# First input chunk on ScalarE's queue, its split taken from the normalised input, 64 keys in the second layer's first tile, and new orders on every engine, in an eight-core transformer kernel

## The chip, the cores and the metric

The kernel runs on eight cores of one Trainium2 chip. The time is in device microseconds (us) of the slowest of the eight cores, the median of several executions. A core has a matrix engine (TensorE, in profile rows PE for the products and PEld for the loading of their weights), VectorE (DVE), ScalarE (ACT), GpSimd (POOL) and SyncE (SP), which here only issues transfers. Each engine works through its own list of instructions in order and meets the others at semaphores. PSUM, into which TensorE writes, has eight banks of 512 float32 columns by 128 partitions.

## The reference

The input is x with 4 rows of 1024 tokens of 128 features. The result is the sum of the input and a gated attention, out of the same normalised input:

```
xn = layernorm(x)                                  # no gain, no bias
s  = attention(xn)                                 # 16 heads of 8, rope, causal in blocks of 32, @ Wout.T
g  = silu(transformer(xn))                         # two layers, below
out = x + s * g

# one layer of the transformer
h = shift_token(t)                                 # the upper 64 features come from the token before
q, k, v = split(h @ wqkv)                          # 8 heads of 64
q, k = l2norm(q) * qs, l2norm(k) * ks              # per head
q, k = rotary_xpos(q, k)
o = local_attention(q, k, v)                       # 64 queries against their window of 64 and the one before
t = t + o @ wo
h = layernorm(shift_token(t)) * lg + lb
a, b = split(h @ w1 + b1)                          # 341 each
t = t + (a * gelu(b)) @ w2 + b2
```

## The kernel before

Two cores share one row of 1024 tokens. Each computes 640 tokens, five tiles of 128 (`TILES`), since the two layers look back and the cores do not talk to each other: the first tiles hold tokens whose results are used by later tokens only. Features lie on the partitions and tokens along the free axis, so a projection takes a tile of tokens as weights and gives a tile of 128 tokens by 512 outputs.

**The stages.** `n_centre`, `n_square`, `n_variance`, `n_logarithm`, `n_inverse` and `n_scale` make the normalised input X, in three chunks of 128, 256 and 256 columns (`ICHUNKS`). `n_shift` (ScalarE) copies X into `R[0]` with its upper half moved by one token. `input_high` and `input_low` (VectorE) split `R[0]` into a high and a low part (`lsplit`); `wqkv_high` (ScalarE) and `wqkv_low` (VectorE) do the same with the weights, each third of them by itself. A projection of the two layers (`q_project:i`, `k_project:i`, `v_project:i`; `i` counts ten tiles, 0 to 4 in the first layer and 5 to 9 in the second) is then three products of 128x512: high by high, low by high, high by low.

Tiles 0 and 5 need only 64 and 32 queries (`NARROW`). For them `q_project` is two or four plain products that take `R` and the unsplit weights and place the heads' groups side by side on the partitions.

Behind the projections of a tile, ScalarE squares q and k (`q_square`, `k_square`), VectorE sums the squares (`q_sum`, `k_sum`) and multiplies by the rotary tables (`q_multiply`, `k_multiply`), GpSimd adds the two halves (`q_add`, `k_add`) and scales by the norm (`q_scale`, `k_scale`), TensorE transposes (`q_turn`, `k_turn`), ScalarE copies out (`q_copy`, `k_copy`). Then come `scores`, `maxima`, `subtract`, `p_turn`, `exps`, `values`, `normalise`, `o_turn`, `output` and `x_add`. The small attention's steps have names that begin with `a_`, those of the feed-forward part names that begin with `f_` (`f_centre`, `f_variance`, `f_ups`, `f_gate`, `f_hidden`, `f_down`, `f_add`), in three chunks to a layer. `tables` (GpSimd) makes the rotary tables, `warm:n` is a product of `mean_w` by itself whose result nobody reads.

**What sets the order.** Four tables of step names, `PE_STEPS`, `ACT_STEPS`, `DVE_STEPS` and `POOL_STEPS`, give each engine its instructions in order, and tables `B_...` give each step of TensorE its PSUM bank. `take(bank, ...)` (line 490 on) lets a step wait until the bank's readers of before are done. ScalarE loads a table when a step needs another set of functions (Ln and Exp in one, Gelu and Tanh in the other). SyncE issues all loads in one queue, in this order: `const`, chunk 0 of x, the q and k thirds of the first layer's weights, the vectors, the rotary tables, chunks 1 and 2 of x, the v third, the small attention's weights and the rest.

In the rows a product of TensorE stands as `ps<-weights,moving` with line 497 (a product) or 506 (a transpose); a float32 product makes two records, one with fp32r operands makes one. `ps<-mean_w` is a warm-up, `ps<-x_in,centre_w` is `n_centre`, `ps<-sq,mean_w` is `n_variance`, `ps<-wqkv,lsplit` is a projection from split operands, `ps<-wqkv_in,R` is a narrow `q_project`, `ps<-X,awt` is `a_project` or, with 32 columns, part of `a_values`, `ps<-hid,w` is `f_down`, `ps<-const,kr` is `k_turn`, `ps<-amask,ident_bf` begins `a_scores`.

## Time and profile before

| what | before |
|---|---|
| median of 3 runs | 140.41 us (140.02 to 140.51) |
| profiled execution | 140.66 us, with a span of 138.9 us on core 3, the slowest |
| spans of the eight cores | 134.9 to 138.9 us |
| TensorE busy | 126.8 us, 91% of the span (weight loads 103.5 us, 75%) |
| VectorE, ScalarE, GpSimd busy | 110.8 us (80%), 90.3 us (65%), 59.2 us (43%) |
| the chain of work that ended last | TensorE 75%, VectorE 8%, issue 5%, ScalarE 4%, GpSimd 3%, DMA 2% |

The span goes from the first to the last instruction of a core; the execution's own time is 1.8 us longer. Busy shares are means over the span, and the stages differ: in the first 20 us the transfers and the normalisation rule, behind them the engines. The granted clock of TensorE in a stretch is given as a share of full speed. All rows below come from this one execution, on core 3 where no other is named.

### The profile page before, as it was taken

To read this page: it belongs to the slowest core of one execution; us is meant where nothing else is said; L and a number is where in the kernel's file an instruction comes from. 1 tells how busy PE (TensorE), PEld (TensorE's weight loads), DVE (VectorE), ACT (ScalarE), POOL (GpSimd) and SP (SyncE) were. 2 spreads that over 40 slices of the span, in tenths; PEclk is the share of its full clock that TensorE was granted. 3 is DMA by queue.
4 is the path that set the end of the run, shared out by engine and by line. 5 is a ranking of instruction groups with operands and counts; after the bars stand their busy time and mean duration, and the time that the engine had idled before them with its cause. 6 is when DMAs were issued, how large, how long until landed. Compare 5 with 4: busy or idle time off the path is not lost.

```text
span 138.9 us, 4574 instructions; the slowest of 8 cores (134.9 to 138.9 us)
## 1 busy us (share of the span) xinstructions
PE 126.8 (91%) x1690; PEld 103.5 (75%) x1690; DVE 110.8 (80%) x252; ACT 90.3 (65%) x206; POOL 59.2 (43%) x67
## 2 busy tenths in 40 slices
PE   5695699998999999999998989999999999989970
PEld 5593478766887989798686858778789888967760
DVE  1063996999999799699898989999999756674683
ACT  3161965999683535695499679868645487269950
POOL 2045455999989960022128363447990000000000
PEclk9999969999999999999999999999999999999998
DMA  3799994051021020000000040004300000000001
GB/s 42 256 269 315 296 287 185 2 117 38 5 58 26 20 62 0 5 0 5 2 0 5 0 111 11 0 0 107 92 5 0 5 0 5 0 5 0 7 24 57
DMA packets 5621, 8.41 MB, mean 61 GB/s; under 512 B 608, under 2 KB 3040, under 8 KB 5600
## 3 DMA queue, kind: packets, MB, share of 16 engines
q1 hardware_dynamic: 5600, 8.12, 21.0%
q8 instruction: 14, 0.23, 0.6%
q14 instruction: 7, 0.06, 0.1%
HBM read 5.71 MB, written 0.28 MB: 43 GB/s over the span
## 4 chain that ended last, share of the span: by engine, by line
PE 75%; DVE 8%; issue 5%; ACT 4%; POOL 3%; DMA 2%; SPq 0%; DVEq 0%; ACTq 0%; POOLq 0%
PE ps L497 59%; PE ps L506 16%; DMA x_in<-in_xT 2%; DVE lsplit L1061 1%; DVE R L1179 1%; POOL kr L1275 1%; ACT gel L947 1%; DVE nt L1084 1%; POOL qr L1263 1%; DVE kcos L1095 1%; DVE ksin L1093 1%; POOL kr L1280 1%; DVE hid L1170 1%; DVE A_OUT L1195 1%; DVE vexp L1032 1%
## 5 line engine op out<-in xcount | busy, mean ns | idle before, releaser
L497 PE MATMUL ps<-wqkv,lsplit 128*128 128x512 f32 x84 | 25.2, 425 | 2.5 <-issue 1.7
L497 PEld LDWEIGHTS ps<-wqkv,lsplit 128*128 128x128 f32 x84 | 14.7, 192 | 6.5 <-issue 2.9
L1263 POOL TENSOR_TENSOR qr<-qcos,qsin 128x512 f32<-128x512 f32 (+2 forms) x10 | 11.4, 1144 | 13.4 <-DVE qcos L1074 13.4
L908 ACT ACTIVATE pT<-ps 128x512 f32<-128x512 f32 (+2 forms) x20 | 10.2, 546 | 8.7 <-PE ps L506 6.4
L1275 POOL TENSOR_TENSOR kr<-kcos,ksin 128x512 f32<-128x512 f32 x10 | 13.2, 1320 | 5.9 <-DVE kcos L1095 5.9
L497 PE MATMUL ps<-fh,w 128*128 128x256 f32 (+7 forms) x72 | 13.3, 328 | 0.1
L786 ACT ACT_TABLE_LOAD x10 | 12.8, 1283 | 0.9 <-PEq L1365 0.7
L1102 DVE TENSOR_REDUCE smax<-ps 128x4 f32<-128x512 f32 (+2 forms) x20 | 11.8, 615 | 0.7 <-PE ps L497 0.7
L1112 DVE TENSOR_TENSOR prob<-ps,smax 128x512 f32<-128x512 f32 (+2 forms) x20 | 11.8, 618 | 0.3
L497 PEld LDWEIGHTS ps<-fh,w 128*128 128x128 f32 (+1 forms) x72 | 10.3, 178 | 1.4 <-issue 0.5
L1269 POOL TENSOR_TENSOR qr<-qr,rnorm 128x512 f32<-128x512 f32 (+2 forms) x10 | 9.6, 957 | 3.3 <-ACT rnorm L876 3.3
L497 PE MATMUL ps<-oT,wo 128*128 128x128 f32 (+2 forms) x80 | 11.0, 280 | 0.0
L1280 POOL TENSOR_TENSOR kr<-kr,rnorm 128x512 f32<-128x512 f32 x10 | 10.4, 1045 | 1.0 <-ACT rnorm L876 0.8
L853 ACT ACTIVATE sq<-ps 128x512 f32<-128x512 f32 (+2 forms) x10 | 5.4, 541 | 8.1 <-PE ps L497 8.1
L497 PEld LDWEIGHTS ps<-oT,wo 128*128 128x128 f32 x80 | 9.9, 191 | 0.8 <-issue 0.4
L506 PE MATMUL ps<-const,prob 128*128 128x128 f32 x70 | 10.5, 278 | 0.0
L497 PE MATMUL ps<-V,pT 128*64 128x65 f32 (+1 forms) x160 | 10.3, 225 | 0.0
L497 PE MATMUL ps<-kT,qT 64*64 64x128 f32 (+1 forms) x288 | 9.4, 269 | 0.0
L497 PEld LDWEIGHTS ps<-VB,pT 128*64 128x64 f32 x128 | 8.1, 137 | 1.7 <-issue 1.6
L1254 POOL TENSOR_TENSOR kexp<-kR,const 128x512 f32<-128x512 f32 (+1 forms) x5 | 4.5, 911 | 10.8 <-PE ps L497 10.8
L497 PEld LDWEIGHTS ps<-V,pT 128*64 128x64 f32 (+1 forms) x160 | 8.9, 134 | 0.3 <-issue 0.3
L497 PE MATMUL ps<-VB,pT 128*64 128x65 f32 x128 | 9.1, 224 | 0.0
(117 smaller groups left out, 312.3 us busy)
## 6 DMA issues: line engine op xcount, KB each, us to landing
VB<-V SPq DMA_DIRECT2D x16, 130.0 KB, 2.3
wqkv_in<-in_wqkv SPq DMA_DIRECT2D x6, 256.0 KB, 7.4
w<-in_w SPq DMA_DIRECT2D x1, 682.0 KB, 11.1
arot<-in_arot SPq DMA_DIRECT2D x1, 640.0 KB, 9.8
wo<-in_wo SPq DMA_DIRECT2D x1, 512.0 KB, 13.6
...
```

The costliest lines, as they stand in the source:

```text
L497: return nc.tensor.matmul(out_, l, r, start=start, stop=stop, skip_group_check=True)
L506: return nc.tensor.matmul(out_, in_, unit, is_transpose=True, start=True, stop=True, skip_group_check=True)
L786: act.add_instruction(mybir.InstLoadActFuncSet(name=nc.get_next_instruction_name(), engine=mybir.EngineType.Activation, act_func_set_id=wh ...
L853: nc.scalar.activation(sq[:, 0, 0:q_width(i)], ps[:, B_Q[i], 0:q_width(i)], ACT.Square).then_inc(l_qsq, 1)
L908: nc.scalar.activation(pT[:, grp, 0:q_chunks(i) * P], ps[:, B_PT[n], 0:q_chunks(i) * P], ACT.Exp).then_inc(l_exp[grp], 1)
L1102: v.tensor_reduce(smax[:, i % 2, PAIRS * grp:PAIRS * grp + nc_], ps[:, B_S[2 * i + grp], 0:nc_ * P].rearrange("p (s k) -> p s k", s=nc_), ...
L1112: v.tensor_tensor(prob[:, i % 2, grp, 0:nc_ * P].rearrange("p (s k) -> p s k", s=nc_), ps[:, B_S[2 * i + grp], 0:nc_ * P].rearrange("p (s ...
L1254: g.tensor_tensor(kexp[:, t % 2, 0:n * P].rearrange("p (b h k) -> p b h k", b=n, h=INGRP), tile(kR, t)[:, P - w:P].rearrange("p (b k) -> p ...
L1263: g.tensor_tensor(qr[:, i % 2, 0:q_width(i)], qcos[:, 0:q_width(i)], qsin[:, 0:q_width(i)], ALU.add).then_inc(l_qadd, 1)
L1269: g.tensor_tensor(q, q, rnorm[:, i % 2, q_norms(i)].unsqueeze(2).broadcast_to([P, q_heads(i), HD]), ALU.mult).then_inc(l_qn, 1)
L1275: g.tensor_tensor(kr[:, i % 2, :], kcos[:], ksin[:], ALU.add).then_inc(l_kadd, 1)
L1280: g.tensor_tensor(hd(kr[:, i % 2, :]), hd(kr[:, i % 2, :]), rnorm[:, i % 2, HEADS:2 * HEADS].unsqueeze(2).broadcast_to([P, HEADS, HD]), AL ...
```

## The change

It has four parts.

1. **Chunk 0 of x** is issued by ScalarE, ahead of its first table load, and no longer by SyncE behind `const`.
2. **The split of chunk 0** is taken from X itself: `input_high:0` and `input_low:0` write two pieces of 64 partitions each, the upper one moved by one token, and no longer wait for `n_shift:0`. The zeros of the first token are written ahead of that, and `centre` (the matrix of `n_centre`) becomes a step of its own behind them.
3. **64 keys in tile 5.** Of the second layer's first tile only the last 64 keys are computed: `k_project:5` is two plain products of 64x256 from `R` and the unsplit weights, `k_turn:5` two transposes, and the steps between them work on 256 columns.
4. **Orders.** All four step tables and the bank tables are written anew, with 36 warm-ups in place of 19.

```diff
@@ SyncE, ScalarE
             sp.dma_start(const[:], a["const"]).then_inc(const_in, 16)
-            load_x(0)
             load_wqkv(0)
...
+            nc.scalar.dma_start(cols(x_in, ICHUNKS[0]), cols(a["xT"], ICHUNKS[0])).then_inc(x_loaded[0], 16)
             load_set(EXP_AND_LN)
@@ VectorE
                 v.memset(R[0][64:P, 0:1], 0.0)
+                for part in range(2):
+                    v.memset(lsplit[0][64:P, part, 0:1].bitcast(F32), 0.0)
...
+            def moved(t):
+                return [(t[0:64, 0:P], X[0:64, 0:P]), (t[64:P, 1:P], X[64:P, 0:P - 1])]
...
             def input_high(n):
                 L, c = n // NCH, n % NCH
+                if n == 0:
+                    dve.wait_ge(zeros_made, 1)
+                    dve.wait_ge(n_x, 1)
+                    last = [v.tensor_copy(hi, x) for hi, x in moved(lsplit[0][:, 0])][-1]
+                    last.then_inc(l_hi, 1)
+                    return
...
             def input_low(n):
                 dve.wait_ge(l_hi, n + 1)
+                if n == 0:
+                    last = [v.tensor_tensor(lo, x, hi.bitcast(F32), ALU.subtract) for (lo, x), (hi, _) in zip(
+                        moved(lsplit[0][:, 1]), moved(lsplit[0][:, 0]))][-1]
+                    last.then_inc(l_split, 1)
+                    return
@@ 64 keys
+        def k_rows(i):
+            return P // 2 if i == TILES else P
...
             def k_project(i):
                 take(B_K[i], (l_ksq, i + 1), (l_kmul, i + 1))
-                project(i, 1, B_K[i], l_k)
+                if i == TILES:
+                    L, w = i // TILES, k_width(i)
+                    pe.wait_ge(wqkv_loaded[3 * L + 1], 16)
+                    pe.wait_ge(f_x, NCH * (L - 1) + 1)
+                    for r in range(P // k_rows(i)):
+                        last = mm(ps[64 * r:64 * r + 64, B_K[i], 0:w], R[2 * L][:, P - k_rows(i):P],
+                                  wqkv_in[:, INNER + w * r:INNER + w * r + w])
+                    last.then_inc(l_k, 1)
+                else:
+                    project(i, 1, B_K[i], l_k)
...
-                for c in range(PAIRS):
+                for c in range(k_width(i) // P):
@@ PE_STEPS, where the second layer begins
-    a_scores:2 p_turn:8 a_out_turn:0 p_turn:9 f_down:0 f_centre:1 values:4 q_project:5 f_variance:1 k_project:5
-    q_project:6 a_turn:1 k_project:6 o_turn:4 f_ups:3 f_ups:4 output:4 f_ups:5 q_turn:5 f_centre:2 a_values:2
-    a_values:3 f_down:1 f_variance:2 k_turn:5 a_output:1 v_project:5 v_project:6 scores:5 q_project:7 k_turn:6
+    a_scores:2 output:3 a_turn:0 a_turn:1 f_down:0 f_centre:1 values:4 f_variance:1 q_project:5 q_project:6
+    k_project:5 k_project:6 o_turn:4 f_ups:3 f_ups:4 v_project:5 a_output:0 f_ups:5 k_turn:5 a_output:1 q_turn:5
+    output:4 f_down:1 a_values:2 f_centre:2 v_project:6 f_variance:2 scores:5 a_values:3 q_project:7 k_project:7
```

Other orders that change: VectorE does `wqkv_low:0` ahead of `n_scale:0`, and `k_sum:0` and `q_sum:0` ahead of `q_multiply:0` and `k_multiply:0`; TensorE does `v_project:0` ahead of `a_project:3` and no longer in the dense part, and a warm-up, `warm:33`, stands ahead of `scores:0`; GpSimd makes `tables:2` ahead of `q_add:0`, where it stood behind `q_scale:4`; on VectorE `f_add:1` stands ahead of `a_spread:2` and `a_spread:3`.

TensorE's list at the start of the program, before the change (lines of the kernel, product, its operands, shape and count):

```order
L497 MATMUL ps<-mean_w 128x128 x4
L497 MATMUL ps<-x_in,centre_w 128x128
L497 MATMUL ps<-mean_w 128x128
L497 MATMUL ps<-sq0,mean_w 128x128
L497 MATMUL ps<-mean_w 128x128 x14
L497 MATMUL ps<-wqkv,lsplit0 128x512 x3
L497 MATMUL ps<-wqkv_in,R0 64x256 x2
L497 MATMUL ps<-x_in,centre_w 128x256 x2
L497 MATMUL ps<-sq0,mean_w 128x256 x2
```

The same place now:

```order
L510 MATMUL ps<-mean_w 128x128 x5
L510 MATMUL ps<-x_in,centre_w 128x128
L510 MATMUL ps<-mean_w 128x128
L510 MATMUL ps<-sq0,mean_w 128x128
L510 MATMUL ps<-mean_w 128x128 x20
L510 MATMUL ps<-wqkv_in,R0 64x256 x2
L510 MATMUL ps<-mean_w 128x128
L510 MATMUL ps<-wqkv,lsplit0 128x512 x3
L510 MATMUL ps<-mean_w 128x128 x5
L510 MATMUL ps<-x_in,centre_w 128x256 x2
L510 MATMUL ps<-mean_w 128x128
L510 MATMUL ps<-sq0,mean_w 128x256 x2
```

Twenty warm-ups stand where fourteen stood, the narrow `q_project:0` has moved ahead of `k_project:0`, and warm-ups lie between the later steps of the normalisation.

ScalarE's list at the start, before the change (`R0<-X` is `n_shift:0`, `wqkv<-wqkv_in` are `wqkv_high:0` and `:1`):

```order
L786 ACT_TABLE_LOAD
L794 ACTIVATE sq0<-ps 128x128
L800 ACTIVATE sq0<-ps,floor 128x128
L805 ACTIVATE sq0<-sq0 128x128
L810 ACTIVATE R0<-X 64x128 x2
L829 ACTIVATE wqkv<-wqkv_in 128x512 x2
L853 ACTIVATE sq<-ps 128x256
L858 ACTIVATE sq<-ps 128x512
```

And now:

```order
L986 DMA x_in<-in_xT 128x128
L808 ACT_TABLE_LOAD
L816 ACTIVATE sq0<-ps 128x128
L822 ACTIVATE sq0<-ps,floor 128x128
L851 ACTIVATE wqkv<-wqkv_in 128x512 x2
L827 ACTIVATE sq0<-sq0 128x128
L832 ACTIVATE R0<-X 64x128 x2
L880 ACTIVATE sq<-ps 128x512
L875 ACTIVATE sq<-ps 128x256
```

The transfer is first of all, and the two weight halves have moved ahead of `n_inverse:0` (`sq0<-sq0`).

TensorE's list near the end, from the last outputs to the last statistics, before the change (`oT,wo` is `output`, `R1,centre_w` is `f_centre`, `fsq,mean_w` is `f_variance`):

```order
L497 MATMUL ps<-oT,wo 128x128 x4
L506 MATMUL ps<-const,on 128x128 x4
L497 MATMUL ps<-hid,w2 128x160 x3
L497 MATMUL ps<-R1,centre_w 128x256
L497 MATMUL ps<-oT,wo 128x128 x4
L497 MATMUL ps<-amask,ident_bf 32x128 x16
L497 MATMUL ps<-kexp,qA 32x128 x16
L497 MATMUL ps<-fsq,mean_w 128x256
L497 MATMUL ps<-R1,centre_w 128x128
```

And now:

```order
L510 MATMUL ps<-R1,centre_w 128x256
L510 MATMUL ps<-amask,ident_bf 32x128 x16
L510 MATMUL ps<-kexp,qA 32x128 x16
L510 MATMUL ps<-oAT,awt 128x128
L519 MATMUL ps<-const,oA 128x128
L510 MATMUL ps<-oT,wo 128x128 x4
L510 MATMUL ps<-fsq,mean_w 128x256
L519 MATMUL ps<-const,pA 128x128 x8
L510 MATMUL ps<-R1,centre_w 128x128
L510 MATMUL ps<-hid,w2 128x160 x3
```

`a_scores:4` (`amask,ident_bf` and `kexp,qA`) has moved ahead of `output:9`, `f_variance:4` follows `output:9` directly, and `f_down:3` (`hid,w2`) has moved behind the last `f_centre`.

## Rows read from the trace of the kernel before

**Rows 1.** Busy time by stretch: stretch, length, each engine, clock, DMA share, GB/s.

```profile
40.00:50.00 10.00, 9.99 (x182) 8.53 (x182) 9.18 (x19) 5.70 (x13) 9.84 (x12) 1.00 0.25 56
```

**Rows 2.** The chain of waits in order of time: start, us, what.

```profile
1.17 3.37 DMA x_in<-in_xT
...
10.38 1.50 issue
```

**Rows 3.** Timeline, first 25 us: start, us, engine, line, [idle before <-releaser].

```profile
0.74 0.37 SPq L441 DMA_DIRECT2D const<-in_const  x1
...
1.14 2.08 PE L497 MATMUL ps<-mean_w 128*128 128x128 f32 x8 [1.14 <-DVE mean_w L978]
...
4.67 0.77 PE L497 MATMUL ps<-x_in,centre_w 128*128 128x128 f32 x2 [1.45 <-DMA x_in<-in_xT]
...
6.38 4.00 PE L497 MATMUL ps<-mean_w 128*128 128x128 f32 x28
...
8.41 1.15 ACT L829 ACTIVATE wqkv<-wqkv_in 128x512 fp32r<-128x512 f32 x2
8.49 0.76 DVE L1056 CAST lsplit<-R 128x128 fp32r<-128x128 f32 x1 [0.76 <-ACT R L810]
...
9.95 1.84 DVE L1005 TENSOR_TENSOR wqkv<-wqkv_in,wqkv 128x512 fp32r<-128x512 f32 x2
...
11.88 0.94 PE L497 MATMUL ps<-wqkv,lsplit 128*128 128x512 f32 x3 [1.50 <-issue]
...
12.76 0.65 PE L497 MATMUL ps<-wqkv_in,R 128*64 128x256 f32 x4
...
14.80 0.73 POOL L1263 TENSOR_TENSOR qr<-qcos,qsin 128x256 f32<-128x256 f32 x1 [2.41 <-DVE qcos L1074]
...
20.93 4.09 PE L497 MATMUL ps<-wqkv,lsplit 128*128 128x512 f32 x15
```

**Rows 4.** The same timeline of TensorE on core 6.

```profile
3.54 0.77 PE L497 MATMUL ps<-x_in,centre_w 128*128 128x128 f32 x2 [0.31 <-DMA x_in<-in_xT]
...
9.34 0.94 PE L497 MATMUL ps<-wqkv,lsplit 128*128 128x512 f32 x3
...
17.18 3.69 PE L497 MATMUL ps<-wqkv,lsplit 128*128 128x512 f32 x15
```

**Rows 5.** Spans and mean granted clocks of two cores.

```profile
core 3: 138.9 us, clock 0.983
...
core 6: 134.9 us, clock 0.977
```

**Rows 6.** TensorE by stretch: stretch, length, busy, clock, DMA share, GB/s.

```profile
16.00:18.00 2.00, 1.34 (x17) 1.00 0.92 274
18.00:20.00 2.00, 2.00 (x6) 0.53 0.99 294
20.00:22.00 2.00, 2.00 (x7) 0.62 0.84 301
```

**Rows 7.** DMA issues: KB each and median us from issue to landing.

```profile
const<-in_const SPq DMA_DIRECT2D x1, 68.5 KB, 2.0
```

**Rows 8.** Warm-ups in two stretches: ns min/median/max, first and last start in us.

```profile
L497 PE MATMUL ps<-mean_w x7: 377/421/421, 6.4 to 7.7; 128*128 128x128 f32 x7
...
L497 PE MATMUL ps<-mean_w x20: 274/275/275, 7.9 to 10.0; 128*128 128x128 f32 x20
```

**Rows 9.** Timeline of TensorE where the second layer begins.

```profile
76.23 1.53 PE L497 MATMUL ps<-hid,w 128*128 128x256 f32 x6 [0.32 <-DVE hid L1170]
...
77.82 0.60 PE L506 MATMUL ps<-const,kr 128*128 128x128 f32 x4
...
81.48 0.94 PE L497 MATMUL ps<-wqkv,lsplit 128*128 128x512 f32 x3 [0.63 <-DVE lsplit L1061]
```

**Rows 10.** Timeline near the end, from 122 us on.

```profile
122.78 0.28 PE L497 MATMUL ps<-amask,ident_bf 32*32 32x128 bf16 x16 [0.66 <-DVE pA L1022]
...
124.20 0.47 ACT L925 ACTIVATE fsq<-ps,floor 128x256 f32<-128x256 f32 x1 [1.26 <-PE ps L497]
```

More of the change, by code:

```diff
@@ new lines @@
+B_VAR = (1, 0, 4)
+B_APROJ = (1, 5, 0, 6, 2, 3, 5, 6, 7, 4, 4, 1)
+B_ASCORE = (2, 3, 4, 0, 1)
+B_AV = (6, 4, 5, 4, 3)
+B_APT = (1, 2, 0, 1, 6)
+B_AO = (6, 0, 5, 1, 6)
+B_AOT = (4, 2, 7, 0, 6)
+B_AS = (7, 5, 6, 0, 6)
+B_Q = (0, 0, 0, 3, 5, 3, 6, 0, 6, 5)
+B_K = (1, 2, 5, 2, 0, 4, 5, 5, 1, 7)
+B_V = (7, 6, 4, 7, 6, 4, 0, 5, 4, 7)
+B_QT = (1, 6, 7, 4, 4, 2, 3, 0, 4, 7)
+B_KT = (4, 1, 3, 0, 0, 1, 1, 5, 6, 4)
+B_S = (1, 6, 1, 2, 7, 3, 5, 0, 4, 7, 3, 2, 3, 0, 1, 0, 4, 6, 7, 4)
+B_PT = (6, 7, 2, 4, 2, 3, 1, 4, 5, 2, 7, 2, 7, 3, 1, 2, 6, 1, 4, 7)
@@ new lines @@
+    norm_floor:0 norm_log:0 n_square:2 wqkv_high:2 n_logarithm:1 n_inverse:1 n_logarithm:2 norm_inverse:0
+    n_inverse:2 n_shift:1 n_shift:2 q_square:1 v_copy:0 k_square:1 masks:0 k_square:2 norm_floor:1 q_square:2
+    norm_log:1 norm_inverse:1 k_copy:0 norm_floor:2 q_copy:0 v_copy:1 v_copy:2 wqkv_high:3 wqkv_high:4 q_square:3
+    norm_log:2 k_square:3 norm_inverse:2 exps:0 exps:1 norm_floor:3 k_copy:1 q_square:4 norm_log:3 v_copy:3
+    q_copy:1 k_square:4 k_copy:2 norm_inverse:3 q_copy:2 o_copy:0 norm_floor:4 norm_log:4 norm_inverse:4 q_copy:3
@@ L178 @@
+    f_hidden:9 f_hidden:10 f_hidden:11 a_maxima:4 a_subtract:4 x_add:9 f_scale:4 f_add:3 a_normalise:3
+    a_normalise:4 f_scale:5 gate_product:0 f_hidden:12 f_hidden:13 f_hidden:14 gate:0 f_hidden:15 f_hidden:16
+    f_hidden:17 f_add:4 f_add:5 gate_product:1 gate_product:2 gate:1 gate:2
 """
 POOL_STEPS = """
-    value_ones:0 sum_ones:0 tables:0 tables:1 q_add:0 k_add:0 a_rotate:0 a_rotate:1 a_rotate:2 a_rotate:3
-    q_scale:0 k_scale:0 q_add:1 k_add:1 q_scale:1 q_add:2 k_scale:1 k_add:2 q_add:3 q_scale:2 k_scale:2 q_scale:3
@@ L182 @@
-    k_add:3 k_scale:3 q_add:4 k_add:4 k_scale:4 a_expand:0 a_expand:1 q_scale:4 tables:2 a_rotate:4 a_rotate:5
-    tables:3 a_expand:2 a_expand:3 a_expand:4 q_add:5 q_add:6 q_scale:5 k_add:5 k_scale:5 k_add:6 k_scale:6
-    q_scale:6 q_add:7 k_add:7 q_scale:7 k_add:8 k_scale:7 q_add:8 q_scale:8 k_scale:8 k_add:9 q_add:9 k_scale:9
-    q_scale:9
+    value_ones:0 tables:0 tables:1 tables:2 sum_ones:0 q_add:0 k_add:0 a_rotate:0 a_rotate:1 k_scale:0 a_expand:0
+    a_rotate:2 q_scale:0 q_add:1 k_add:1 q_scale:1 k_scale:1 a_rotate:3 k_add:2 q_add:2 k_scale:2 q_scale:2
@@ L186 @@
+    q_add:3 k_add:3 q_scale:3 k_scale:3 k_add:4 k_scale:4 q_add:4 q_scale:4 a_rotate:4 a_rotate:5 tables:3
+    a_expand:1 a_expand:2 q_add:5 k_add:5 k_scale:5 q_scale:5 a_expand:3 q_add:6 k_add:6 q_scale:6 k_scale:6
+    q_add:7 k_add:7 k_scale:7 q_scale:7 q_add:8 q_scale:8 k_add:8 k_scale:8 k_add:9 q_add:9 q_scale:9 k_scale:9
+    a_expand:4
 """
@@ L421, in table_width @@
         def table_width(L, which):
-            return (TILES + (L == 1 and which == 0)) * HD
+            return (TILES + (L == 1)) * HD
         def values_ready(i):
```

173 lines of the change are left out of this document (82 added, 91 removed).

## The prediction

> **What bounds the kernel now.** I read four views in this order: busy time by stretch, the chain of waits, the timeline of the first 25 us, and the same start on other cores.
>
> Once the dense part has begun, TensorE has no slack to speak of: between 40 and 50 us it is busy 9.99 of 10 us, with GpSimd beside it at 9.84 [rows 1]. Whatever is lost before that stretch is not won back in it. The chain of waits shows what comes before: 3.37 us for the first input chunk, later an empty 1.50 us ahead of the first projection [rows 2].
>
> The timeline spells out that front. Four warm-up products run from 1.14 us, TensorE then stands until the chunk is there and centres it at 4.67; fourteen warm-ups follow from 6.38; VectorE ends the low half of the weights at 11.79 (9.95 + 1.84); `k_project:0` starts at 11.88, and the first product of the dense part, `q_project:1`, at 20.93 [rows 3].
>
> Eight cores run the same program, which makes a free experiment of it. On core 6 the chunk comes early: it centres at 3.54, starts `k_project:0` at 9.34 and `q_project:1` at 17.18 [rows 4], and ends after 134.9 us where core 3 needs 138.9 [rows 5]. The 3.75 us by which its `q_project:1` is ahead are 4.0 us at the end: **the start counts one for one.** The second half differs too: from `k_project:0` to `q_project:1` core 6 takes 7.84 us (9.34 to 17.18), core 3 9.05. Core 3 lost the 1.2 us because its granted clock was 0.53 and 0.62 between 18 and 22 us, that is at the lower level, 1.2 GHz, for much of the stretch; between 16 and 18 us TensorE had been busy for only 1.34 of 2 us [rows 6].
>
> **The change part by part.** The sum is made against the profiled execution, 140.66 us (span 138.9 and 1.8 around it); that is 0.25 above the median of 140.41.
>
> *Input chunk on ScalarE's queue.* The chunk no longer stands behind `const` in SyncE's queue; ScalarE issues it before its table load, when it has nothing else to do. `const`, the first issue now, lands after 2.0 us [rows 7] where the chunk takes 3.37. Issued at 0.74 like `const`, the chunk would be there between 2.74 (as `const`) and 4.1 (3.37 after an issue 0.43 earlier, at 0.74 in place of 1.17). I take 3.1, nearer `const`. Then the transfer no longer decides: five warm-ups do. Two records make one warm-up; at first they start 0.217 us apart (seven from 6.4 to 7.7), later 0.111 (twenty from 7.9 to 10.0) [rows 8], so one costs 0.43 at the low rate and 0.22 at the high one. Four end at 3.22 (1.14 + 2.08), the fifth at 3.65. The centring product moves from 4.67 to 3.65.
>
> *Twenty warm-ups instead of fourteen, `q_project:0` ahead of `k_project:0`.* The gap from centring to the first of the long run is 1.71 us (6.38 less 4.67), so it begins at 5.36. At the high rate throughout it takes 4.4 us, at the low one throughout 8.5. Behind it stand `q_project:0` (0.65 [rows 3]) and one warm-up, so `k_project:0` starts at 10.6 at best and 14.8 at worst. On core 3 the rate rose 3.3 us after the centring; put there (6.95), 3.7 warm-ups are slow and 16.3 fast, 5.2 us in all, and `k_project:0` comes at 11.4. The other operand is not later: VectorE's front chain ended at 11.79. It now starts 1.02 earlier with the centring, has no 0.76 of waiting for the shifted copy ahead of the split, and does one of the two low weight halves (0.92, half of 1.84) before X is there; against it, ScalarE's two weight halves (1.15) now stand ahead of `n_inverse:0` [rows 3]. That makes 11.79 - 1.02 - 0.76 - 0.92 + 1.15 = 10.2. So the warm-ups decide. I take 11.5, a gain of 0.4 (bounds: gain 1.3, loss 2.9).
>
> *From there to `q_project:1`.* VectorE now sums before it multiplies, and the second variance product waits for that multiply; five warm-ups stand ahead of the next centring. Against 7.84 without the fall of the clock I count 8.0. With the stretch filled (warm-ups, and `v_project:0` put where TensorE waited for X) I expect the clock to hold: `q_project:1` at 19.5, **1.4 us earlier** (bounds: 2.5 earlier to 2.9 later).
>
> *`v_project:0` leaves the dense part.* Five projections take 3.69 us on core 6 [rows 4], so one is 0.74 that now lies in a wait; `warm:33` gives back 0.22. **0.5 gained** (0 if TensorE waits there for something else, 0.7 at most).
>
> *`tables:2` before `q_add:0`.* Two more GpSimd products stand ahead of the first rotary sum. GpSimd sat idle 2.41 us in front of that sum [rows 3]; that hides them. Without this cover the sum would come up to 1.7 us later, and `q_turn:0` behind it. Counted at nothing.
>
> *64 keys.* `k_project:5` becomes two 64x256 products like `q_project:0` (0.65) in place of three of 128x512 (0.94 [rows 3]); `k_turn:5` two transposes in place of four, which take 0.60 [rows 9]. VectorE's two rotary products and the square behind the sum halve, beside TensorE. At that place TensorE waits 0.32 us for `f_down:1` and 0.63 for the low split [rows 9]; the new order puts projections and turns ahead of `f_down:1`, and `f_add:1` ahead of the two spreads. All together at most 1.5 us, at worst nothing. I take **0.6**, since other waits will be late next: the gelu's table load stands in front of it as before.
>
> *The end.* `f_variance:4` stands behind `a_scores:4`, which waits 0.66 us for VectorE's `pA`; ScalarE idles 1.26 us for that variance [rows 10]. Now `a_scores:4` stands before `output:9`, and the variance follows `output:9` directly. ScalarE's queue then runs through to the last gelu. Nothing to 1.26; I take **0.9**.
>
> Sum: 1.4 + 0.5 + 0.6 + 0.9 = 3.4; 140.66 less 3.4 is 137.3 us.
>
> *A rule against the first edit.* The rows show 2.0 us for the first transfer and 3.4 for the second; they do not show whether the queue or the traffic makes the difference. The Trainium skill, "DMA: Bandwidth & Descriptors", section "Issuing engines are not separate DMA queues", says that transfers from any engine run on the same 16 DMA engines and interleave, so that a second issuer only saves the time of the issue. By that rule the chunk would land at 4.1, not 3.1.
>
> **The rivals.**
>
> 1. *The chunk lands hardly sooner* (4.1, 0.43 for the issue alone). For it: on core 3 the chunk took 1.4 us longer than `const`, on core 6, which centres at 3.54, it did not; so it is not the place in the queue alone. Centring at 4.24, 0.6 later than above: 137.9. The rule above is this case.
>
> 2. *The clock falls again between 17 and 22 us.* For it: TensorE still waits for the multiply, the key product and X. Against: each wait is shorter or filled. It costs the 1.2 us that core 3 has over core 6: 138.5. One of eight cores is enough, since the slowest counts.
>
> 3. *The new order pays nothing in the dense part.* The waits in the middle and at the end move elsewhere, and `v_project:0` was hidden anyway. For it: GpSimd is as full as TensorE there [rows 1]. Only the start's 1.4 is left: 139.3.
>
> 4. *Slower: the rate stays low through the warm-ups.* Twenty-two products now stand ahead of `k_project:0` after the centring. If they all run at 0.43, it starts at 14.8; with core 3's 9.05 us from there, `q_project:1` comes at 23.9, 2.9 late. Less 0.5, 0.6 and 0.9, the end is 0.9 later: 141.6. It decides from a `k_project:0` later than some 13.9. Against it: on core 3 the rate rose within the fourteen, and TensorE is busy from 1.14 on with a shorter gap.
>
> **How the numbers follow.** Forecast 0.42 (136.0 to 138.5 by its own bounds), rival 1 0.15, rival 2 0.17, rival 3 0.15, rival 4 0.11. The likeliest gives 137.3. The range reaches down to 135.4, where the start gains 2.5, `v_project:0` 0.7 and middle and end together 2.1, and up to 139.8, which takes in rivals 1 to 3 with half a microsecond for what rival 3 may lose besides; about 2 in 10 lie outside. This kernel's runs lie 0.5 us apart, so half a per cent (0.7 us) is about what can be told from no change. Faster than that means under 139.7: the forecast, rivals 1 and 2 and half of rival 3, less 0.05 for an order in which every wait was counted from another order: 0.76. Same, the other half of rival 3 and that 0.05: 0.13. Slower, rival 4: 0.11.
>
> **What would show it.** In the profile after: the chunk's landing before 3.5 us and the first centring near 3.65; the first projection between 10.6 and 11.8 with no empty stretch ahead of it; `q_project:1` near 19.5 at a granted clock of 1.00; no wait of TensorE for the low split around 80 us; ScalarE's Ln for `f_variance:4` directly behind its table load. The prediction is wrong if the warm-ups run slow beyond 9 us, if the clock falls on a core before 22 us, or if TensorE stands before `scores:0` or `f_down` for longer than a microsecond.

## The result and the profile after

The changed kernel takes 138.53 us (median of 4 runs, 138.04 to 138.78) against 140.22 us (139.75 to 140.51) of the kernel before on the same chip: a ratio of 0.988, interval 0.984 to 0.992. That is 1.2% faster, 1.7 us by the medians; by the two profiled executions it is 140.66 to 138.78, 1.9 us. Forecast were 3.4, to 137.3, with a range of 135.4 to 139.8. The range and the direction held; half of the gain is missing. The ratios, here and below, leave out the executions that count as slow (over 1.5% above the fastest of their kernel, or with one die over 1% behind the other at a lower clock), while the medians are over all.

The start of core 3 in the timeline of the changed kernel, the answer to [rows 3] (start, us, engine, line, [idle before <-releaser]):

```profile
0.74 0.40 ACTq L986 DMA_DIRECT2D x_in<-in_xT  x1
...
3.63 0.29 DVE L1010 TENSOR_TENSOR centre_w<-const,mean_w 128x128 f32<-128x128 f32 x1 [2.40 <-DMA const<-in_const]
...
3.97 0.80 PE L510 MATMUL ps<-x_in,centre_w 128*128 128x128 f32 x2 [0.33 <-DVE centre_w L1010]
...
5.72 6.83 PE L510 MATMUL ps<-mean_w 128*128 128x128 f32 x40
...
12.48 0.65 PE L510 MATMUL ps<-wqkv_in,R 128*64 128x256 f32 x4
...
13.30 0.94 PE L510 MATMUL ps<-wqkv,lsplit 128*128 128x512 f32 x3
...
21.04 1.01 PE L510 MATMUL ps<-wqkv,lsplit 128*128 128x512 f32 x3
```

The first centring comes 0.70 us earlier than before, at 3.97; but the twenty warm-ups (40 records) take 6.83 us, so `k_project:0` starts at 13.30, which is 1.42 **later** than before. `q_project:1` (the row at 21.04) is where it was. The same steps on core 6, the answer to [rows 4]:

```profile
3.44 0.63 PE L510 MATMUL ps<-x_in,centre_w 128*128 128x128 f32 x2
...
4.76 4.63 PE L510 MATMUL ps<-mean_w 128*128 128x128 f32 x40
...
10.18 0.93 PE L510 MATMUL ps<-wqkv,lsplit 128*128 128x512 f32 x3
...
17.89 1.04 PE L510 MATMUL ps<-wqkv,lsplit 128*128 128x512 f32 x3
```

The same forty records take 4.63 us there. Both cores need the same from `k_project:0` to `q_project:1` (7.74 and 7.71 us), and the spans differ by what they differ by at `k_project:0`, the answer to [rows 5]:

```profile
core 3: 137.0 us, clock 0.999
...
core 6: 133.8 us, clock 1.000
```

The warm-ups of core 3 in two stretches, the answer to [rows 8] (ns min/median/max, first and last start):

```profile
L510 PE MATMUL ps<-mean_w x21: 421/421/421, 5.7 to 10.0; 128*128 128x128 f32 x21
...
L510 PE MATMUL ps<-mean_w x18: 274/275/275, 10.4 to 12.3; 128*128 128x128 f32 x18
```

21 of the 40 run at the low rate, a start every 0.21 us, and 18 at the high one, every 0.11. TensorE's busy time by stretch on the same core, the answer to [rows 1, 6]:

```profile
6.00:10.00 4.00, 4.00 (x21) 1.00 0.97 288
18.00:20.00 2.00, 2.00 (x20) 1.00 0.95 281
20.00:22.00 2.00, 2.00 (x10) 1.00 0.94 278
40.00:50.00 10.00, 10.00 (x172) 1.00 0.08 17
```

The fall of the granted clock between 18 and 22 us is gone (1.00 in place of 0.53 and 0.62). In the first row the granted clock stands at 1.00 too, although the warm-ups run at half their later rate: that column does not show this slow stretch. Between 40 and 50 us TensorE is as full as before.

The DMA issues of core 3 (KB, us to landing), the answer to [rows 7]:

```profile
const<-in_const SPq DMA_DIRECT2D x1, 68.5 KB, 2.9
...
x_in<-in_xT ACTq DMA_DIRECT2D x1, 64.0 KB, 3.0
```

Both transfers are now on the way together; the chunk is there sooner, and `const`, which took 2.0, takes 2.9. In the middle and at the end the waits of [rows 9] and [rows 10] have gone or shrunk. TensorE no longer idles ahead of `f_down:1` and `a_scores:4`, and ScalarE idles 0.87 us in place of 1.26 ahead of the logarithm of `f_variance:4`. The three in the timeline of core 3:

```profile
75.62 1.46 PE L510 MATMUL ps<-hid,w 128*128 128x256 f32 x6
...
119.13 0.28 PE L510 MATMUL ps<-amask,ident_bf 32*32 32x128 bf16 x16
...
121.79 0.47 ACT L951 ACTIVATE fsq<-ps,floor 128x256 f32<-128x256 f32 x1 [0.87 <-PE ps L510]
```

**Two measures for what follows.** In the changed kernel every core needs 123.6 to 123.7 us from `k_project:0` to the end (7.71 to 7.74 to `q_project:1`, 115.9 to 116.0 behind it). Before, on three cores (0, 2 and 3) the granted clock fell to 0.50 somewhere between 16 and 22 us; the other five, below the cores with an undisturbed clock, needed 125.4 to 125.6 (7.83 to 7.84 and 117.5 to 117.8). Four of these five, cores 4 to 7, show a granted clock of 0.81 for some ten us from 21 or 23 us on. Core 1 shows none of it and needs as much, 125.4, so that stretch explains none of the difference to the changed kernel. So a part of the order behind `k_project:0` can be weighed to a tenth of a microsecond in one profiled execution, and the time itself is set by the latest `k_project:0` of eight cores, which is much less steady. By these measures the change gains 1.75 us behind `k_project:0` on a core with an undisturbed clock; core 3 gains 3.3 there (126.99 to 123.69), the rest of it because its clock no longer falls.

### The profile page after: what moved, and what is told of

It is laid out like the page before. It is cut to its first block and busy times, and to the rows that moved or that the text cites. A ratio compares the mean times of both kernels' runs of the same rounds, so it can differ in the third digit from the quotient of the medians.

```text
span 137.0 us, 4646 instructions; the slowest of 8 cores (133.8 to 137.0 us)
## 1 busy us (share of the span) xinstructions
PE 129.7 (95%) x1723; PEld 106.4 (78%) x1723; DVE 108.9 (80%) x256; ACT 89.0 (65%) x206; POOL 58.0 (42%) x67
## 5 line engine op out<-in xcount | busy, mean ns | idle before, releaser
L510 PE MATMUL ps<-wqkv,lsplit 128*128 128x512 f32 x81 | 24.4, 421 | 0.1
L1310 POOL TENSOR_TENSOR qr<-qcos,qsin 128x512 f32<-128x512 f32 (+2 forms) x10 | 11.5, 1148 | 14.0 <-DVE qcos L1120 14.0
L510 PEld LDWEIGHTS ps<-wqkv,lsplit 128*128 128x128 f32 x81 | 13.7, 188 | 4.0 <-issue 1.2
L1322 POOL TENSOR_TENSOR kr<-kcos,ksin 128x512 f32<-128x512 f32 (+1 forms) x10 | 12.7, 1270 | 6.0 <-DVE kcos L1142 6.0
L510 PE MATMUL ps<-mean_w 128*128 128x128 f32 x72 | 13.2, 348 | 1.3 <-DVE mean_w L1005 1.1
L510 PEld LDWEIGHTS ps<-mean_w 128*128 128x128 f32 x72 | 12.4, 258 | 2.2 <-DVE mean_w L1005 1.1
L808 ACT ACT_TABLE_LOAD x10 | 12.8, 1283 | 1.3 <-PEq L1413 1.2
L510 PE MATMUL ps<-fh,w 128*128 128x256 f32 (+7 forms) x72 | 13.1, 327 | 0.1
L934 ACT ACTIVATE pT<-ps 128x512 f32<-128x512 f32 (+2 forms) x20 | 10.1, 541 | 3.6 <-PE ps L519 2.7
L1328 POOL TENSOR_TENSOR kr<-kr,rnorm 128x512 f32<-128x512 f32 (+1 forms) x10 | 10.3, 1027 | 2.8 <-ACT rnorm L898 2.6
L1130 DVE TENSOR_REDUCE nt<-sq 128x8 f32<-128x512 f32 (+1 forms) x10 | 6.5, 649 | 4.8 <-ACT sq L880 4.8
L939 ACT ACTIVATE oT<-ps 128x512 f32<-128x512 f32 (+2 forms) x10 | 5.5, 546 | 6.4 <-PE ps L519 5.1
L880 ACT ACTIVATE sq<-ps 128x512 f32<-128x512 f32 (+1 forms) x10 | 5.7, 570 | 6.0 <-PE ps L510 5.9
```

Of the source, the lines that this page charges most:

```text
L510: return nc.tensor.matmul(out_, l, r, start=start, stop=stop, skip_group_check=True)
L808: act.add_instruction(mybir.InstLoadActFuncSet(name=nc.get_next_instruction_name(), engine=mybir.EngineType.Activation, act_func_set_id=wh ...
L880: nc.scalar.activation(sq[:, 1, 0:k_width(i)], ps[:, B_K[i], 0:k_width(i)], ACT.Square).then_inc(l_ksq, 1)
L934: nc.scalar.activation(pT[:, grp, 0:q_chunks(i) * P], ps[:, B_PT[n], 0:q_chunks(i) * P], ACT.Exp).then_inc(l_exp[grp], 1)
L1130: v.tensor_reduce(nt[:, i % 2, k_norms(i)], hd(sq[:, 1, 0:k_width(i)]), AX_X, ALU.add).then_inc(l_ksum, 1)
L1310: g.tensor_tensor(qr[:, i % 2, 0:q_width(i)], qcos[:, 0:q_width(i)], qsin[:, 0:q_width(i)], ALU.add).then_inc(l_qadd, 1)
```

## The experiments

The theory after the result: the gain behind `k_project:0` came, 2.0 us from `q_project:1` on, and the start ate the rest, because the warm-ups keep their low rate (a start every 0.21 us) for long on the cores where TensorE stood idle ahead of the centring. The first rival: the rate rises when it rises, whatever the order. A second, for the gain: its terms are not those of the sum. Each ratio below is to runs of the kernel before on the same chip.

**Eight warm-ups ahead of the centring.**

```diff
-    warm:0 warm:1 warm:2 warm:3 warm:4 n_centre:0 warm:5 n_variance:0 warm:6 warm:7 warm:8 warm:9 warm:10 warm:11
+    warm:0 warm:1 warm:2 warm:3 warm:4 warm:6 warm:7 warm:8 n_centre:0 warm:5 n_variance:0 warm:9 warm:10 warm:11
```

> The changed kernel with eight warm-ups ahead of the first centring in place of five, and seventeen behind it in place of twenty. First theory (the warm-ups keep their low rate for longer on the cores where TensorE stood idle ahead of the centring, and this is what the slowest core lost): TensorE is busy until 4.9 us on every core, the first centring starts at 4.7 to 4.9 on all of them, the spacing of the records falls to 0.11 us before 7 us everywhere, k_project:0 starts between 10.3 and 11.2 on all cores, the slowest span is 134.5, the time 136.2 us. Rival (the rate rises when it rises, whatever stands ahead of it): k_project:0 still spread over some 3 us with the latest near 13, the time 138.5 us.

Measured: ratio 0.987 (0.980 to 0.993), where the changed kernel has 0.988: no gain in the time. On seven cores the centring starts at 4.72 and on one at 4.40; the rate rises between 4.1 and 6.9 us on all eight (4.8 to 10.4 in the changed kernel), and `q_project:0` starts between 9.4 and 10.5 (9.3 to 12.5). So far the theory holds. But `k_project:0` comes at 10.9 to 13.1, late for another reason. The timeline of core 2:

```profile
8.65 1.04 DVE L1089 CAST lsplit<-X 64x128 fp32r<-64x128 f32 x2
8.86 0.75 POOL L1283 TENSOR_TENSOR lrot<-ltab,vecs 128x320 f32<-128x320 f32 x1 [5.46 <-DMA ltab<-in_ltab]
...
9.72 1.14 DVE L1036 TENSOR_TENSOR wqkv<-wqkv_in,wqkv 128x512 fp32r<-128x512 f32 x1
...
10.79 1.59 DVE L1103 TENSOR_TENSOR lsplit<-X,lsplit 64x128 fp32r<-64x128 f32 x2
...
12.52 0.94 PE L510 MATMUL ps<-wqkv,lsplit 128*128 128x512 f32 x3 [0.98 <-DVE lsplit L1103]
```

TensorE waits 0.98 us for the split. From 8.86 on GpSimd makes its tables, and beside them VectorE's steps take 1.04, 1.14 and 1.59 us. All eight cores wait there, 0.19 to 1.60 us. On core 6, which waits longest, the granted clock then falls to 0.50 between 13.5 and 17 us although the six warm-ups behind `k_project:0` stand as before: it needs 9.35 us to `q_project:1` in place of 7.72, and makes this profiled execution one of 140.05 us.

**Fourteen warm-ups behind it.**

```diff
-    warm:12 warm:13 warm:14 warm:15 warm:16 warm:17 warm:18 warm:19 warm:20 warm:21 warm:22 warm:23 warm:24
+    warm:18 warm:19 warm:20 warm:21 warm:22 warm:23 warm:24
```

> The changed kernel with fourteen warm-ups between the first variance and q_project:0 in place of twenty. First theory (the number of warm-ups at the low rate is the price on the slowest core): six fewer at 0.43 make up to 2.6 us, so that the latest k_project:0 starts near 10.9 in place of 13.3; the early cores stay near 10.1, where VectorE's split ends; time 136.4 us. Rival (fewer warm-ups leave TensorE at the low rate during the first projections, and the granted clock falls again between 17 and 22 us as in the kernel before): from k_project:0 to q_project:1 some cores need 8.5 to 9.2 us in place of 7.74, and the time stays at 137.6 to 138.5 us.

Measured: ratio 0.989 (0.981 to 0.996), no better than the changed kernel. In the profiled execution seven cores start `k_project:0` at 9.8 to 10.8, five of them after a wait of 0.27 to 1.07 us for the split, and all eight need 7.71 to 7.73 from there to `q_project:1`. That does not show that fourteen are enough for the clock: in four of the other five executions one core has a mean granted clock of 0.969 to 0.988, and in three of these the time is 139.5 to 141.3 us, while the four executions of the changed kernel have no core below 0.992. Where in those executions the clock fell was not recorded. The eighth core of the profiled execution:

```profile
4.28 0.79 PE L510 MATMUL ps<-x_in,centre_w 128*128 128x128 f32 x2 [0.63 <-DVE centre_w L1010]
...
6.02 5.56 PE L510 MATMUL ps<-mean_w 128*128 128x128 f32 x28
...
12.34 0.93 PE L510 MATMUL ps<-wqkv,lsplit 128*128 128x512 f32 x3
```

Its chunk and constants landed late, TensorE stood idle 0.63 us, and even fourteen warm-ups take 5.56. Fewer of them shorten the penalty and do not remove its cause: one late core in eight is enough.

**The chunk back on SyncE's queue.**

```diff
             sp.dma_start(const[:], a["const"]).then_inc(const_in, 16)
+            load_x(0)
...
-            nc.scalar.dma_start(cols(x_in, ICHUNKS[0]), cols(a["xT"], ICHUNKS[0])).then_inc(x_loaded[0], 16)
```

> The changed kernel with the first input chunk back in SyncE's queue behind the constants. What the prediction said (the chunk gains 1.0 us by its own queue): centring 1.0 us later, time 139.5 us. Rival, that only the time of an issue was saved: on cores with no late packets the chunk lands at 3.4 in place of 3.04, the centring is 0.4 later, and since TensorE then stands idle ahead of it on every core, the low rate lasts longer; time 138.9 to 140.0 us. Second rival (the constants, which land sooner when they are alone, decide): 138.5 us.

Measured: ratio 0.998 (0.995 to 1.001). Without the new queue the time shows nothing of the whole change. The chunk lands at 4.3 to 4.8 on all eight cores (middle 4.6, in the changed kernel 3.0 to 3.8, middle 3.3), the constants at 2.6 to 2.8; the first centring is at 4.4 to 4.9, the rate rises at 8.4 to 10.6 everywhere, `k_project:0` starts at 12.8 to 13.7. By the ratios (0.998 and 0.988) the chunk's queue is worth 1.4 us, which fits the prediction's view and the first rival alike. The landing tells them apart: 1.3 us on the middle core, where the prediction had 1.0 and an issue saves 0.43. The low rate lasts long on every core, as the first rival said. The second rival falls: the constants land at 2.7 and decide nothing.

**128 keys again.**

```diff
         def k_rows(i):
-            return P // 2 if i == TILES else P
+            return P
```

(with `k_project:5` from the split operands and the table's row of tile 0 again)

> The changed kernel with all 128 keys in tile 5 again (three products of 128x512 from the split operands, four transposes, full width in the steps between). The prediction's term for the 64 keys, 0.6 us: time 139.1 us. By the products alone (0.29 of projection, 0.30 of transposes, nothing waits) 0.6 as well, while a wait behind k_add or k_turn would make it up to 1.5: 140.0 us. Rival (that stretch is bound elsewhere): 138.5 us.

Measured: ratio 0.995 (0.991 to 0.999). From `q_project:1` to the end 117.4 us on all cores in place of 115.9: the part is worth 1.47 in this order. The products and transposes account for less than half of it (0.6). Part of the rest shows as waits for VectorE and GpSimd, whose steps on the keys are twice as wide: VectorE waits 0.30 us for `k_add:5`, and TensorE 0.30 us for VectorE. The changed kernel has neither wait. `k_add:5` and TensorE's wait in the 128-key version, and then `k_add:5` in the changed kernel (all core 3):

```profile
69.30 1.28 POOL L1322 TENSOR_TENSOR kr<-kcos,ksin 128x512 f32<-128x512 f32 x1 [2.77 <-DVE kcos L1142]
...
70.56 0.42 PE L510 MATMUL ps<-vexp,pTA 128*32 128x36 f32 x8 [0.30 <-DVE qcos L1120]
```

```profile
70.74 0.73 POOL L1322 TENSOR_TENSOR kr<-kcos,ksin 128x256 f32<-128x256 f32 x1 [1.48 <-DVE kcos L1142]
```

**`v_project:0` back in the dense part.**

```diff
-    n_variance:1 n_variance:2 a_project:0 a_project:1 a_project:2 a_values:0 v_project:0 a_project:3 a_project:4
-    a_project:5 a_project:6 q_project:1 a_project:7 k_project:1 k_project:2 a_project:8 q_project:2 q_project:3
+    n_variance:1 n_variance:2 a_project:0 a_project:1 a_project:2 a_values:0 a_project:3 a_project:4
+    a_project:5 a_project:6 q_project:1 a_project:7 k_project:1 k_project:2 v_project:0 a_project:8 q_project:2 q_project:3
```

(ScalarE's `v_copy:0` moved behind `k_square:1`)

> The changed kernel with v_project:0 back in the dense part, behind k_project:2. In the runs so far every core needs 123.65 us from k_project:0 to the end (7.72 to q_project:1, 115.93 behind it), whatever came before; that stretch is the measure here. Prediction's term: v_project:0 was taken out of full work and put into a wait, 0.5 us: the stretch becomes 124.15. If all of its 0.74 us lay in a wait: 124.4. Rival (TensorE had other work to pull into that wait, so that the place makes no difference): 123.65.

Measured: ratio 1.002 (0.998 to 1.006), 124.9 to 125.0 us from `k_project:0` to the end: 1.3 us, more than the step itself takes. The timeline of TensorE on core 2 shows two waits that the changed kernel has not. The first is the one that `v_project:0` had filled; the stretch to `q_project:1` stays at 7.72 to 7.74, so filling it cost nothing there. The second, for ScalarE's copy of V, came in with the move:

```profile
16.46 1.76 PE L510 MATMUL ps<-X,awt 128*128 128x32 f32 x8 [0.57 <-DVE vexp L1063]
...
22.20 0.67 PE L510 MATMUL ps<-X,awt 128*128 128x256 f32 x2 [0.78 <-ACT V L905]
```

**No warm-ups behind `k_project:0`.**

```diff
-    warm:25 q_project:0 warm:26 k_project:0 warm:27 warm:28 warm:29 warm:30 warm:31 n_centre:1 n_centre:2 warm:32
+    warm:25 q_project:0 warm:26 k_project:0 n_centre:1 n_centre:2
```

> The changed kernel without the six warm-ups between k_project:0 and the second variance product. First theory (they keep TensorE from standing idle there, and so the granted clock up): on some cores the granted clock falls to 0.5 to 0.6 between 17 and 22 us, and these need 8.5 to 9.3 us from k_project:0 to q_project:1 in place of 7.72, as in the kernel before. Rival (the clock is held by something else, the longer run of warm-ups or the other order): every core keeps 7.7 or less (down to 6.6, if the six stood in the way of the next centring).

Measured: ratio 0.998 (0.995 to 1.001). Six of eight cores need 125.2 to 127.0 us behind `k_project:0`, two 123.8. TensorE by stretch on core 3:

```profile
16.00:18.00 2.00, 2.00 (x14) 0.50 0.87 268
18.00:20.00 2.00, 2.00 (x7) 0.50 1.04 325
20.00:22.00 2.00, 2.00 (x6) 0.50 0.84 313
```

The granted clock is at its lower level again, 1.2 GHz, as in the kernel before. Without the fillers TensorE stands idle for 1.62 us ahead of the second variance product, on all eight cores, where the changed kernel has 0.29; on six of them the clock falls 1 to 2 us later, on two it does not. In each of the ten executions two to seven cores have a mean granted clock below 0.99, in the changed kernel's four none. So the six fillers hold it here, but only against this wait: with eight ahead they stood too, and the clock of core 6 fell behind its 1.60 us of waiting for the split.

**`a_scores:4` behind `output:9` again.**

```diff
-    values:9 output:8 f_ups:9 f_ups:10 o_turn:9 f_ups:11 f_centre:4 a_scores:4 a_out_project:1 a_out_turn:2
-    output:9 f_variance:4 a_turn:3 a_turn:4 f_centre:5 f_down:3 f_variance:5 a_output:3 a_output:4 f_ups:12
+    values:9 output:8 f_ups:9 f_ups:10 o_turn:9 f_ups:11 f_centre:4 a_out_project:1 a_out_turn:2
+    output:9 a_scores:4 f_variance:4 a_turn:3 a_turn:4 f_centre:5 f_down:3 f_variance:5 a_output:3 a_output:4 f_ups:12
```

> The changed kernel with a_scores:4 behind output:9 again, so that f_variance:4 waits for it. Prediction's term: 0.9 us from k_project:0 to the end, 124.55 in place of 123.65; by the wait of TensorE for pA alone, 0.66: 124.3. Rival (the end is set elsewhere, since the last gelus and not that variance follow without a gap): 123.65 to 123.85.

Measured: ratio 1.001 (0.997 to 1.005), 125.3 to 125.5 us: the place costs 1.75 from `k_project:0` to the end. Both waits stand in the timeline of core 7:

```profile
122.27 0.47 ACT L951 ACTIVATE fsq<-ps,floor 128x256 f32<-128x256 f32 x1 [1.41 <-PE ps L510]
...
123.20 1.12 PE L519 MATMUL ps<-const,pA 128*128 128x128 f32 x8 [0.97 <-DVE pA L1053]
```

**GpSimd's tables behind the first split.**

```diff
                 pool.wait_ge(vecs_in, 16)
+                pool.wait_ge(l_split, 1)
```

> The changed kernel in which GpSimd begins its rotary tables only once the first split is done (a wait for the first count of the split ahead of each). Theory (VectorE's steps take 0.8 to 1.2 us in place of 0.22 to 0.69 when they run beside GpSimd's tables, and on the cores with an early chunk it is this that sets k_project:0): the two pieces of the low part take 0.3 us each on every core, none of the low weight halves takes more than 0.7, the split ends before 9.3 on early cores, and k_project:0 there is set by the warm-ups alone, 10.1 us; the latest core, which is held by its warm-ups, is not helped, time 138.3 us. q_multiply:0 does not wait for the tables (they end some 4.8 us behind the split). Rival (VectorE's times have another reason, or the tables come too late for q_multiply:0): low parts still 0.8 us, or a longer stretch from k_project:0 to q_project:1 than 7.72.

Measured: ratio 0.986 (0.979 to 0.994), not to be told from the changed kernel's 0.988. The low part of the split on core 7, in the changed kernel and here:

```profile
9.15 0.76 POOL L1283 TENSOR_TENSOR lrot<-ltab,vecs 128x320 f32<-128x320 f32 x1 [5.14 <-DMA ltab<-in_ltab]
9.21 1.60 DVE L1103 TENSOR_TENSOR lsplit<-X,lsplit 64x128 fp32r<-64x128 f32 x2
```

```profile
8.86 0.58 DVE L1103 TENSOR_TENSOR lsplit<-X,lsplit 64x128 fp32r<-64x128 f32 x2
9.61 0.75 POOL L1284 TENSOR_TENSOR lrot<-ltab,vecs 128x320 f32<-128x320 f32 x1 [5.53 <-DVE lsplit L1103]
```

On all eight cores each of the two pieces takes 0.28 to 0.29 us and a low weight half 0.69; in the changed kernel seven of eight cores had a piece of 0.75 to 0.84. `k_project:0` to the end stays at 123.65, so the tables come early enough. One part of the theory missed: on the five cores that centre by 3.5 us `k_project:0` comes at 10.2 to 11.5 and not at 10.1, since the warm-ups set it there too, as they did on all cores of the changed kernel's profiled execution. The latest core is still one with a late landing: centring at 3.91, the rate rises at 9.1, `k_project:0` at 12.66. Its price is not the split's.

**Both together**: seven warm-ups ahead of the centring, fourteen behind it, and the tables behind the split.

```diff
-    warm:0 warm:1 warm:2 warm:3 warm:4 n_centre:0 warm:5 n_variance:0 warm:6 warm:7 warm:8 warm:9 warm:10 warm:11
-    warm:12 warm:13 warm:14 warm:15 warm:16 warm:17 warm:18 warm:19 warm:20 warm:21 warm:22 warm:23 warm:24
+    warm:0 warm:1 warm:2 warm:3 warm:4 warm:6 warm:7 n_centre:0 warm:5 n_variance:0 warm:8 warm:9 warm:10 warm:11
+    warm:12 warm:13 warm:18 warm:19 warm:20 warm:21 warm:22 warm:23 warm:24
...
+                pool.wait_ge(l_split, 1)
```

> The changed kernel with seven warm-ups ahead of the first centring and fourteen behind it, and with GpSimd's tables behind the first split. Theory (two things set k_project:0 on the latest core: warm-ups at the low rate behind an idle gap, and VectorE's split beside GpSimd's tables; both are taken away): the first centring starts near 4.3 on all cores, VectorE's split ends between 10.0 and 10.5 on all of them, k_project:0 starts there, the cores lie within 1 us of each other, and with the 123.65 us behind it the slowest span is 134.3, the time 136.2 us. Rival (fewer warm-ups and a later centring leave the rate low at the first projections, or some other start-up step takes their place): k_project:0 at 11.5 or later on some core, time 137.3 us or more.

Measured: 136.06 us (135.67 to 136.09, 5 runs), ratio 0.973 (0.970 to 0.976): better than both kernels. `k_project:0` starts at 9.6 to 10.5. The cores:

```profile
core 2: 134.2 us, clock 0.995
core 3: 133.2 us, clock 1.000
...
core 7: 134.2 us, clock 1.000
```

They lie within 1.0 us of each other, where the changed kernel has 3.2. Core 7 is the one with the latest `k_project:0`, TensorE's timeline:

```profile
4.29 0.63 PE L510 MATMUL ps<-x_in,centre_w 128*128 128x128 f32 x2
...
10.51 0.94 PE L510 MATMUL ps<-wqkv,lsplit 128*128 128x512 f32 x3
```

Its constants landed at 3.56 and its chunk at 3.73, each later than on all cores but one of the changed kernel's profiled execution, and TensorE did not stand idle for them. Edits of these three kinds, each taken alone above, left the ratio at 0.986 to 0.989; together they gain what none of them gains by itself. Which of the three could be left out was not run.

**The three parts alone, in the orders of the kernel before.** First the 64 keys (the functions of the change for them, with their row of the rotary table and `centre` as a step of its own; the other orders, the loads and the split as before; cut here):

```diff
+        def k_rows(i):
+            return P // 2 if i == TILES else P
...
             def k_project(i):
                 take(B_K[i], (l_ksq, i + 1), (l_kmul, i + 1))
-                project(i, 1, B_K[i], l_k)
+                if i == TILES:
```

> The kernel before with the 64 keys of tile 5 alone, in the old orders. Undone in the new order the part cost 1.47 us behind q_project:1. Before, that stretch is 117.0 to 118.0 us (117.6 in the middle). Prediction's term: 0.6 less, 117.0. If the part is worth what its removal cost: 116.1. Rival (the old order hides it, since f_down:1 and the split set the pace there): 117.6.

Measured: ratio 1.001 (0.999 to 1.003); 117.1 to 117.2 us behind `q_project:1`, so some 0.45 gained against the middle of before, where the removal from the new order cost 1.47. `f_down:1` waits for `f_hidden` as before:

```profile
74.19 1.53 PE L510 MATMUL ps<-hid,w 128*128 128x256 f32 x6 [0.32 <-DVE hid L1203]
```

Then `v_project:0` in the wait for X:

```diff
-    n_variance:1 n_variance:2 a_project:0 a_project:1 a_project:2 a_values:0 a_project:3 a_project:4 a_project:5
+    n_variance:1 n_variance:2 a_project:0 a_project:1 a_project:2 a_values:0 v_project:0 a_project:3 a_project:4 a_project:5
-    q_turn:0 v_project:0 v_project:1 k_turn:0 a_project:9 a_project:10 q_turn:1 v_project:2 k_project:4 k_turn:1
+    q_turn:0 v_project:1 k_turn:0 a_project:9 a_project:10 q_turn:1 v_project:2 k_project:4 k_turn:1
```

(`v_copy:0` moved behind `q_square:1`)

> The kernel before with v_project:0 moved ahead of a_project:3, in the old orders otherwise. Before, undisturbed cores need 125.4 us from k_project:0 to the end. Prediction's term 0.5: 124.9. If the part is worth what its removal cost in the new order (1.3): 124.1. Rival (the place makes no difference in this order): 125.4.

Measured: ratio 1.001 (0.996 to 1.005); 125.3 to 125.5 us on seven cores, nothing gained. It is 0.5 shorter behind `q_project:1` and as much longer ahead of it (8.28 in place of 7.83): of its 0.8 us only some 0.35 fell into an empty wait there. And the tail:

```diff
-    f_ups:10 f_ups:11 a_scores:3 output:8 o_turn:9 f_down:3 f_centre:4 output:9 a_scores:4 f_variance:4 f_centre:5
+    f_ups:10 f_ups:11 a_scores:3 output:8 o_turn:9 f_down:3 f_centre:4 output:9 f_variance:4 a_scores:4 f_centre:5
```

> The kernel before with f_variance:4 directly behind output:9 and a_scores:4 behind it, in the old orders otherwise. Prediction's term for this place 0.9 (ScalarE's 1.26 us of waiting for that variance): 124.5 us from k_project:0 to the end in place of 125.4 on cores with an undisturbed clock. If only TensorE's 0.66 of waiting for pA counts: 124.7. If the part is worth what its removal cost in the new order (1.75): 123.65. Rival (the small attention's scores are then as late as the variance was): 125.4.

Measured: ratio 1.000 (0.997 to 1.003). On three of the five cores with an undisturbed clock 124.4 to 124.5 us from `k_project:0` to the end, 0.9 less as forecast, on the other two 125.1. ScalarE's logarithm waits for nothing there, and TensorE's wait has shrunk, core 2:

```profile
119.36 0.28 PE L497 MATMUL ps<-amask,ident_bf 32*32 32x128 bf16 x16 [0.23 <-issue]
119.54 0.47 ACT L925 ACTIVATE fsq<-ps,floor 128x256 f32<-128x256 f32 x1
```

None of the three shows in the time, since cores with a fallen clock or a late `k_project:0` set it.

## Why half of the gain came

On core 3, the slowest in both profiled executions, the prediction's sum and what was measured (us):

| stretch | before | after | change | forecast |
|---|---|---|---|---|
| to `k_project:0` | 11.88 | 13.30 | +1.42 | -0.4 |
| to `q_project:1` | 9.05 | 7.74 | -1.31 | -1.0 |
| to the end of the span | 117.97 | 115.96 | -2.01 | -2.0 |
| sum | | | -1.90 | -3.4 |

**The step that failed is the one on the twenty warm-ups**, where it says that on core 3 the rate rose 3.3 us after the centring, put the rise there, and took `k_project:0` at 11.5. It rose 6.4 us after it, at 10.4, and forty records took 6.83 us in place of 5.2. The bound on the far side (14.8) held; the 10.6 to 11.8 that the profile was to show did not, and by the prediction's own sign (warm-ups slow beyond 9 us) its account of the start is wrong. What came instead is the mechanism of the fourth rival, at some half of its price. The other operand of that step came out: the split ends at 10.39 on core 3, where 10.2 was worked out, and the warm-ups decide as it said. What that step took for a property of the order is one of the landing. In the six versions here that share the start of the changed kernel (that itself, 128 keys, `v_project:0` back, no fill, tail, tables later; 48 cores), the 31 on which the first centring starts by 3.5 us see the rate rise at 4.8 to 7.5; the nine with a centring up to 3.85 at 5.0 to 7.5; of the eight later ones seven at 9.0 to 10.5 and one at 5.4. Where TensorE never stands idle ahead of the centring (seven ahead), it rises by 6.7 on all eight. That the idle time ahead of the centring matters is shown by the runs that filled it; why the step from a quarter of a microsecond on is so large is not, and within a group the rise still lies where it will.

The step ahead of it, the landing, was right for the middle core and not for the one that counts. Chunks land at 3.0 to 3.8 where 3.1 was taken, and "five warm-ups do" was true on the four cores that centre at 3.44. On the late ones it is the constants, with `centre_w` behind them, that are waited for, if by little: on core 3 `centre_w` is done at 3.92 and the chunk, at 3.8, is late as well. The constants share the transfers with the chunk now and came at 2.9 to 3.6 in place of 2.5 to 2.8. The rule of the Trainium skill, "DMA: Bandwidth & Descriptors", section "Issuing engines are not separate DMA queues", says that transfers of all issuers interleave on the same 16 engines. The trace agrees in this: `const` went from 2.0 to 2.9 us on core 3. Its other half, that only the time of an issue is saved, would have made 0.43; measured between the version with SyncE's queue and the changed kernel were 1.3 us on the middle core, so the first rival did not come true.

**The clock** held, as forecast: no core needs more than 7.74 us to `q_project:1`. The reason was put into the warm-ups and `v_project:0`. It is the warm-ups: without the six the clock falls on six of eight cores although `v_project:0` stays where it is, and with `v_project:0` back in the dense part no core's clock falls there.

**The terms behind `q_project:1`** add up to the 2.0 that core 3 shows, and that is partly luck. Core 3's clock was still low until 21.5 us before; core 1, with an undisturbed clock, goes from 117.6 to 115.9, a gain of 1.65. 64 keys: forecast 0.6, alone 0.45, undone 1.47. `v_project:0`: forecast 0.5, alone 0, undone 1.3. The end: forecast 0.9, alone 0.3 to 0.9, undone 1.75. Undone one by one in the new order the three cost 4.5 together, though all of the new order gains 1.8 on a core with an undisturbed clock; alone in the old order they bring 0.8 to 1.4. An order that has been laid out for a part makes it dear to take away, and one that hasn't has other work in its place. The estimate from single rows, 2.0, came between the two.

**What was not in the prediction at all**: VectorE's low halves were taken at 0.92 each from a row of two, of which one took 0.68 and one, beside GpSimd's tables, 1.23; alone they take 0.69, and the pieces of the split 0.28 in place of 0.8. The Trainium skill, "GPSIMD Engine Reference", section "1. Specifications", says that GpSimd shares its ways into SBUF with VectorE, with contention for VectorE's instructions with two SBUF inputs or in a 2-port mode; the trace agrees (1.60 us beside the tables, 0.58 without them, for the same two subtractions). In the changed kernel's profiled execution no core waits for the split; where the warm-ups end earlier it is next in line (eight cores with eight ahead, five with fourteen behind).
